# Reordering the opening of an eight-core transformer layer: left sums, statistics, squares and the ring of absolute sums

## The chip, the cores and the metric

The kernel runs on the 8 cores of one Trainium2 chip, two dies of four cores each. Every core takes 2048 of the 16384 tokens and all the weights; nothing is exchanged between cores. The metric is the device time in microseconds of the slowest core. Each core has TensorE (PE; its weight loads are shown apart as PEld), VectorE (DVE), ScalarE (ACT), GpSimd (POOL) and SyncE (SP). Each engine works through its own list of instructions in order and meets the others through semaphores. Here SP does nothing but issue loads, and POOL issues the loads of x and all stores.

## The reference, cut to what matters

```python
xn = layernorm(x)                                  # over 2048 features, eps 1e-5
q, k, v = xn @ Wq.T, xn @ Wk.T, xn @ Wv.T          # each 2048 x 2048
# per token: 16 heads of 128; softmax over the heads of the same token
s = softmax(q k^T / sqrt(128)) v, then @ Wo.T
quantize(w) = clip(round(w / (mean(abs(w)) + 1e-8)), -1, 1)
h = sigmoid(xn @ quantize(w1).T) * (xn @ quantize(w2).T)     # 5632 wide
out = x + s * silu(h @ quantize(w3).T)
```

Two things matter for the change. Nothing can be projected before the layer norm of the tokens is there, and no column of w1 or w2 can be quantized before the mean of |w| over the whole matrix is known: all of w1 and w2 (88 pieces of 1 MB) has to pass through the core once just for two means, before it is loaded again to be multiplied.

## The kernel before, in words

**Products.** Every matrix product is done as 2 x 2 blocks with seven block products in place of eight. The two operands of these are sums of blocks: the left sums (`left_sum`, four VectorE operations on a weight unit in `lb`, L872 to L881) and the right sums (`tsum`, 16 operations on the normalized tokens in `xr`, L839 to L845, semaphore `s_ts`). A sub-unit n has seven positions; slot m = 7n + pos is one product of eight 128x512 matmuls (L733). The PSUM results are carried out by ScalarE copies at positions 0, 2 and 3 (`snapshot`, L1088, L1093, L1098, semaphore `s_snap`) and by VectorE additions at positions 1, 4, 5 and 6 (`combine`, L895 to L910, semaphore `s_cc`). Position 5 of a sub-unit waits for the copy of position 3, because it goes on accumulating in the same bank.

**The order of the work** is a written-out plan, the class `Plan`: for each slot a list of further tasks for TensorE, VectorE, ScalarE and POOL, done behind that slot's product, combine or snapshot, and for SP one list of loads sorted by a key in slots. Engines take these lists strictly in order, so a task that waits holds back everything behind it on that engine.

**The opening.** The tokens are four blocks of 512 (`k` 0 to 3). A block needs its squares on ScalarE (`square`, L1052, eight per block, through two buffers `sq`: square g waits until TensorE has read square g-2), column sums on TensorE (`stats`, L668 and L672), then `stat` on VectorE (six operations, L805 to L817, with a reciprocal of 3.35 us) with `root` on ScalarE between its third and fourth (L1057), then 16 operations of `norm` (L823 scales, L831 shifts, semaphore `s_nd`, 16 a block). Blocks 0 and 1 are normalized ahead of the slots; the weights of unit 0 are cast by ScalarE before that. Blocks 2 and 3 are done inside the slots of the first sub-units, because sub-units 0 to 4 use blocks 0 and 1 alone. The 16 right sums of blocks 2 and 3 stand in slots 19 to 26.

**The weights** of a unit come as two loads of 1 MB into the two buffers `wf` (L499); a load waits until the cast (L1075) of the load two before it is done. A unit of sub-units 0 to 9 serves one sub-unit (7 slots); later ones serve two (14 slots).

**The ring of absolute sums.** The 88 pieces of w1 and w2 pass through five buffers `ab` (L507); ScalarE sums their absolute values (L1125), piece k at slot 34 + (315 - 34)k/88, so one about every 3.2 slots. The buffers lie on memory that the opening uses for x, the squares and the statistics, so the first five loads wait for the opening to be over: for all 32 right sums (`s_ts` at 32). In SP's list the loads of the ring stand 12 slots ahead of their use. The list runs: ..., weight loads 8 and 9 (keys 16, 17), `ab` 0 (22), weight loads 10 and 11 (23, 24), `ab` 1 (25), `ab` 2 (28), weight load 12 (30), `ab` 3 and weight load 13 (31), `ab` 4 (34), `ab` 5 (37), weight loads 14 and 15 (37, 38), ... Weight loads 10 and 11 belong to unit 5, whose casts are ScalarE tasks of slots 29 and 30; 12 and 13 belong to unit 6.

Of the kernel before, what the change touches and what calls it, by code (L numbers as in the profile page):

```python
# [50 lines left out]
class Plan:  # L51
# [50 lines left out]
    def fill(self):  # L102
        units, first, last = self.units, self.first, self.last
        pe, dve, act, pool, sp = self.pe, self.dve, self.act, self.pool, self.sp
# [42 lines left out]
        for k in range(self.nab):  # L147
            at = s0 + (end - s0) * k // self.nab
            act[at].append(("ab", k))
            sp.append((at - 12, ("ab", k)))  # L150
        dve[end + 4].append(("gam", 0))
        pe[end + 5].append(("gam", 0))
        dve[end + 6].append(("gamf", 0))
# [3 lines left out]
        for k in range(48):  # L157
            at = z0 + 5 + (k // 3) * 14 + (0, 3, 6)[k % 3]
# [35 lines left out]
        at = A0 + SET_SLOTS * i3 + 9  # L194
# [24 lines left out]
                    pool[m + a].append(("ost", n, c))  # L219

        pe[1] += [("st", 2, i) for i in range(8)]
        dve[1].append(("stat", 2))
        act[1].append(("root", 2))
        for i in range(8):
            dve[2 + i].append(("norm", 2, i))
        act[5] += [("sq", 3, i) for i in range(4)]
        act[6] += [("sq", 3, i) for i in range(4, 8)]
        pe[8] += [("st", 3, i) for i in range(8)]
        dve[10].append(("stat", 3))
        act[10].append(("root", 3))  # L230
        for i in range(8):
# [19 lines left out]
        at = [z + 1, z + 2, z + 2, z + 3, z + 3, z + 4, z + 4, z + 5] + [z + 6] * 5 + [d0] * 15 + [d0 + 1] * 5 + [d0 + 2] * 11  # L251
# [31 lines left out]
def build_program():  # L283
# [97 lines left out]
    s_nd, s_ts = sem("nd"), sem("ts")  # L381
# [81 lines left out]
    def sync_program(e):  # L463
# [13 lines left out]
        for _, task in pl.sp:  # L477
            if task[0] == "w":
                i = task[1]
# [21 lines left out]
            elif task[0] == "ab":  # L501
                k = task[1]
                if k >= NAB:
                    e.wait_ge(s_abd, k - NAB + 1)
                else:
                    e.wait_ge(s_ts, 32)
                e.dma_start(out=ab[k % NAB][:], in_=d_w["g" if k < 44 else "u"][k % 44]).then_inc(s_ab[k % NAB], 16)  # L507
            elif task[0] in ("ql", "kl", "vl"):
                what, bl = task
                k = what[0]  # L510
                if bl == 0:
                    for i in range(2):
                        e.wait_ge(s_cst[i], 32 * pl.stores[pl.gv0 - 1][i])
                    e.wait_ge(s_abd, pl.nab)
                elif k == "q":
                    e.wait_ge(s_S, 4 * bl)
                elif k == "v":
                    e.wait_ge(s_T, 4 * bl)
                else:
                    e.wait_ge(s_pk, 4 * bl)  # L520
                    if bl >= 2:
                        e.wait_ge(s_aost, 16 * (bl - 1))
                dst, sm = {"q": (qb, s_ql), "k": (nb, s_kl), "v": (vb, s_vl)}[k]
                e.dma_start(out=dst[:].rearrange("p (h i) r -> p h (i r)", i=8),
                            in_=d_qkv[k][:, :, bl * 128:(bl + 1) * 128].rearrange("h p t -> p h t")).then_inc(sm, 16)
            elif task[0] == "aost":
                bl = task[1]
                e.wait_ge(s_pa, 4 * bl + 4)
                e.dma_start(out=d_ao[:, :, bl * 128:(bl + 1) * 128].rearrange("h p t -> p h t"),
                            in_=nb[:].rearrange("p (h i) r -> p h (i r)", i=8)).then_inc(s_aost, 16)  # L530
            elif task[0] == "aol":
                s, r = task[1], task[2]
                e.wait_ge(s_aost, 256)
                e.wait_ge(s_av, 64)
                if s == 0:
                    e.wait_ge(s_w3st, 16 * len(piece_no))
                else:
                    e.wait_ge(s_p, 7 * pl.o0[0])
                h0, n1 = ((0, 0), (8, 0), (8, 1), (0, 1))[r]
                t0 = n1 * 1024 + s * 512  # L540
                e.dma_start(out=aop[s][r][:], in_=d_ao[h0:h0 + 8, :, t0:t0 + 512].rearrange("h p t -> p h t")
                            ).then_inc(s_aol[r], 16)
            elif task[0] == "rl":
                s, r, g = task[1:]
                for i in range(2):
                    e.wait_ge(s_hst[i], 16 * 22)
                if s == 0:
                    e.wait_ge(s_p, 7 * pl.o0[0 if r == 0 else 1])
                else:
                    e.wait_ge(s_p, 7 * (pl.d0[1] - 1) + FREE1[r] + 1)  # L550
                k0, k1 = HALF[g]
                e.dma_start(out=rb[PHYS[s][r]][:, k0:k1, :], in_=d_h[s, r, :, k0:k1, :]).then_inc(s_rl[r][g], 16)
            elif task[0] == "l8":
                b = task[1]
                m = 7 * pl.d0[0] + b
                if b < 8:

                    ul = subs[pl.d0[0] - 1][3]
                    e.wait_ge(s_cast, 2 * prep_of[ul] + 2)
                    e.wait_ge(s_pv, pl.pv0[prep_of[ul]] + 4)  # L560
                    e.wait_ge(s_p, 7 * (pl.d0[0] - 1))
                    e.wait_ge(s_w3st, 16 * len(piece_no))
                else:
                    e.wait_ge(s_p, m - 8 + 1)
                j, pos = (b % 56) // 7, b % 7
                e.dma_start(out=l8[b % 8][:], in_=d_w3p[j, LBLK[pos]]).then_inc(s_l8[b % 8], 16)
# [232 lines left out]
    def vector_program(e):  # L799
        def stat(k):  # L800
            b = st_banks(k)
            if k > 0:
                e.wait_ge(s_vs, 6 * k)
            e.wait_ge(s_stp, 8 * k + 8)
            e.tensor_scalar(out=st0[:], in0=bank[b[0]][:], scalar1=-1.0 / D, scalar2=None, op0=Alu.mult).then_inc(s_vs, 1)  # L805
            e.wait_ge(s_vs, 6 * k + 1)
            e.tensor_tensor(out=st1[:], in0=st0[:], in1=st0[:], op=Alu.mult).then_inc(s_vs, 1)
            e.wait_ge(s_vs, 6 * k + 2)
            e.scalar_tensor_tensor(out=st1[:], in0=bank[b[1]][:], scalar=1.0 / D, in1=st1[:],
                                   op0=Alu.mult, op1=Alu.subtract).then_inc(s_vs, 1)  # L810
            e.wait_ge(s_as, k + 1)
            e.reciprocal(out=st1[:], in_=st1[:]).then_inc(s_vs, 1)
            e.wait_ge(s_vs, 6 * k + 4)
            if k > 1:
                e.wait_ge(s_nd, 16 * (k - 1))
            e.tensor_copy(out=rs16[k % 2][:], in_=st1[:]).then_inc(s_vs, 1)
            e.tensor_tensor(out=mr16[k % 2][:], in0=st0[:], in1=st1[:], op=Alu.mult).then_inc(s_vs, 1)  # L817
# [95 lines left out]
        def norm_block(k):  # L913
            norm_scale(k, 0)
            for i in range(1, 8):
                norm_scale(k, i)
                norm_shift(k, i - 1)
            norm_shift(k, 7)

        e.memset(epsb[:], EPS_LN).then_inc(s_eps, 1)  # L920
        stat(0)
        norm_block(0)
        stat(1)
        norm_block(1)
        for k in range(4):
            left_sum(0, k)
        for k, h in TORD:
            tsum(0, k, h)
        for m in range(pl.nslot + 2):
# [307 lines left out]
```

## Time and profile before

| | us |
|---|---|
| runs, without the profiler | 2749.11, 2753.34, 2864.26 (median 2753.34) |
| profiled execution, its own time | 2735.37 |
| its span, slowest core (core 7) | 2733.8 |
| spans of the others | 2700.3 to 2720.6 |
| TensorE busy, core 7 | 2565.9 (94% of the span) |
| VectorE, ScalarE, POOL busy, core 7 | 1487.8, 1245.5, 393.5 |

All rows below come from that one profiled execution, and where no core is named, from core 7. A span runs from the first to the last instruction of a core; the profiled execution's time lies 1.6 us above the longest span. Idle times in square brackets stand in front of the instruction they delayed, with the work that ended them.

### The profile page before, as it was taken

Reading aid. Unit: us, or ns where it says so; the run is one execution under the profiler, and the core shown is the slowest. Engines: PE = TensorE matmul, PEld = TensorE weight load, DVE = VectorE, ACT = ScalarE, POOL = GpSimd, SP = SyncE. Lnnn points to the kernel's source line nnn. Section 1 sums busy time; section 2 is a strip of 40 time slices with the busy share of each in tenths; the row PEclk is TensorE's granted clock in tenths of the full one; section 3 lists DMA queues with packets and bytes.
Section 4 is the critical chain, followed back from the end, with each engine's and each line's share of the span. In section 5 each row is a group of like instructions: output and inputs, shape, how many; then the busy total and the mean of one; then the engine's idle time right before and its main releaser. Section 6 shows DMA issues by size and latency. Waiting matters only on the chain.

```text
span 2733.8 us, 39473 instructions; the slowest of 8 cores (2700.3 to 2733.8 us)
## 1 busy us (share of the span) xinstructions
PE 2565.9 (94%) x12196; PEld 1162.3 (43%) x12196; DVE 1487.8 (54%) x2296; ACT 1245.5 (46%) x1856; POOL 393.5 (14%) x472
## 2 busy tenths in 40 slices
PE   4779999999999999999999999999899999979998
PEld 1324444444444444444444444444344444434443
DVE  4843333333456656666777776777564643345333
ACT  4336566656466666645555555545344211101111
POOL 1000111111111111111111121221011111101111
PEclk8878999999999999999999999999999999989999
DMA  9479899999467767757888887787689655585552
GB/s 181 114 235 317 285 312 310 312 317 319 154 218 224 241 216 244 225 158 207 222 222 222 229 221 210 209 215 208 207 291 299 224 157 151 156 275 164 152 154 95
DMA packets 277052, 606.45 MB, mean 222 GB/s; under 512 B 145904, under 2 KB 183920, under 8 KB 236656
## 3 DMA queue, kind: packets, MB, share of 16 engines
q1 hardware_dynamic: 217648, 476.76, 57.2%
q0 software_dynamic: 59200, 127.16, 17.4%
q8 instruction: 105, 1.72, 0.3%
q14 instruction: 99, 0.81, 0.1%
HBM read 510.28 MB, written 101.97 MB: 224 GB/s over the span
## 4 chain that ended last, share of the span: by engine, by line
PE 75%; DMA 10%; DVE 7%; issue 5%; ACT 3%; SPq 0%; DVEq 0%; POOL 0%; ACTq 0%; POOLq 0%
PE bank L733 71%; DMA d_w3p<-lb 2%; DMA wf<-wo 1%; DMA xs<-x 1%; DMA rb<-d_h 1%; DMA wf<-wq 1%; DVE lb L861 1%; PE bank L767 1%; DVE eb L982 1%; DMA wf<-wv 1%; DMA wf<-w 1%; PE bank L783 1%; PE bank L763 1%; ACT eb L1141 0%; PE bank L793 0%
## 5 line engine op out<-in xcount | busy, mean ns | idle before, releaser
L733 PE MATMUL bank<-xr,lb 128*128 128x512 f16 x7616 | 1729.2, 387 | 73.9 <-ACT sn L1098 45.0
L733 PEld LDWEIGHTS bank<-xr,lb 128*128 128x128 bf16 x7616 | 744.9, 99 | 973.2 <-issue 200.8
L733 PE MATMUL bank<-rb,l 128*128 128x512 f16 x2464 | 536.3, 381 | 15.7 <-DMA rb<-d_h 15.7
L733 PEld LDWEIGHTS bank<-rb,l 128*128 128x128 fp8e4 x2464 | 241.8, 98 | 310.0 <-issue 22.1
L901 DVE TENSOR_TENSOR sn<-sn,bank 128x512 f32<-128x512 f32 x168 | 115.2, 686 | 371.8 <-PE bank L733 361.8
L1088 ACT COPY sn<-bank 128x512 f32<-128x512 f32 x168 | 98.5, 587 | 472.5 <-PE bank L733 472.0
L1093 ACT COPY sn<-bank 128x512 f32<-128x512 f32 x168 | 98.3, 585 | 268.2 <-PE bank L733 267.9
L872 DVE TENSOR_TENSOR lb<-lb 128x1024 bf16<-128x1024 bf16 x113 | 89.8, 794 | 227.1 <-ACT lb L1075 220.1
L733 PE MATMUL bank<-ao,lb 128*128 128x512 bf16 x896 | 198.1, 382 | 11.1 <-ACT sn L1098 6.1
L1075 ACT CAST lb<-wf 128x2048 bf16<-128x2048 f32 x90 | 171.2, 1902 | 57.3 <-DMA wf<-wq 22.0
L1080 ACT ACTIVATE lbi<-wf,sml 128x2048 int16<-128x2048 f32 x88 | 177.2, 2013 | 0.0
L1125 ACT ACTIVATE ab<-ab 128x2048 f32<-128x2048 f32 x88 | 168.3, 1914 | 0.0
L1098 ACT COPY sn<-bank 128x512 f32<-128x512 f32 x168 | 99.1, 590 | 147.3 <-PE bank L733 147.0
L1170 ACT ACTIVATE th<-cd 128x512 f16<-128x512 f32 x64 | 40.0, 632 | 249.5 <-DVE cd L905 165.2
L733 PEld LDWEIGHTS bank<-ao,lb 128*128 128x128 bf16 x896 | 87.4, 98 | 121.7 <-issue 23.0
L1158 ACT ACTIVATE thb<-cbh 128x512 f16<-128x512 f16 x176 | 111.7, 636 | 48.6 <-DVE cbh L905 48.5
L1141 ACT ACTIVATE eb<-bank,sml 128x128 bf16<-128x128 f32 x256 | 90.7, 371 | 65.3 <-DVE sml L976 65.3
L996 DVE SCALAR_TENSOR_TENSOR thb<-thb,cbh 128x512 f16<-128x512 f16 x176 | 118.4, 693 | 1.1 <-DVE cbh L895 1.0
L895 DVE TENSOR_TENSOR cbb<-sn,bank 128x512 bf16<-128x512 f32 x64 | 43.9, 687 | 131.1 <-PE bank L733 119.9
L1080 ACT ACTIVATE lb2i<-wf,sml 128x2048 int16<-128x2048 f32 (+1 forms) x48 | 89.7, 1870 | 51.6 <-DMA d_w3p<-lb 51.5
L602 POOL DMA_DIRECT2D d_h<-thb x44 | 33.5, 761 | 530.9 <-DVE thb L996 530.9
L1133 ACT ACTIVATE wf<-wf 128x2048 f32<-128x2048 f32 (+1 forms) x48 | 85.2, 1775 | 48.8 <-DMA wf<-w 48.7
(92 smaller groups left out, 2012.8 us busy)
## 6 DMA issues: line engine op xcount, KB each, us to landing
wf<-w SPq DMA_DIRECT2D x152, 1024.0 KB, 6.8
ab<-w SPq DMA_DIRECT2D x88, 1024.0 KB, 14.0
l<-d_w3p SPq DMA_DIRECT2D x112, 352.0 KB, 3.7
wf<-wo SPq DMA_DIRECT2D x32, 1024.0 KB, 7.8
wf<-wq SPq DMA_DIRECT2D x26, 1024.0 KB, 10.0
wf<-w SPq DMA_DIRECT2D x32, 768.0 KB, 7.1
d_h<-thb POOLq DMA_DIRECT2D x44, 512.0 KB, 5.0
wf<-wk SPq DMA_DIRECT2D x16, 1024.0 KB, 16.3
```

The source lines that it names most:

```text
L733: m_ = e.matmul(out=bank[PBANK[pos]][:], lhsT=lt, rhs=rt, start=(q == 0 and pos not in (2, 5)), stop=end, skip_group_check=True)
L872: e.tensor_tensor(out=L[:, 5, 0:w], in0=a11, in1=a21, op=Alu.subtract).then_inc(s_pv, 1)
L901: e.tensor_tensor(out=sn[3][:], in0=sn[1][:], in1=bank[3][:], op=Alu.add).then_inc(s_cc, 1)
L996: e.scalar_tensor_tensor(out=t, in0=t, scalar=1.0, in1=cbh[n % 2][:, c, :], op0=Alu.add, op1=Alu.mult).then_inc(s_hv, 1)
L1075: e.copy(out=L[:, 2 * half:2 * half + 2, :], in_=src[:]).then_inc(s_cast, 1)
L1080: e.activation(out=lbufi(pi)[:, 2 * half:2 * half + 2, 0:w], in_=src[:, :, 0:w], func=Act.Copy, scale=inv[:, col:col + 1]).then_inc(s_cast, 1)
L1088: e.copy(out=sn[0][:], in_=bank[0][:]).then_inc(s_snap, 1)
L1093: e.copy(out=sn[1][:], in_=bank[0][:]).then_inc(s_snap, 1)
L1098: e.copy(out=sn[2][:], in_=bank[2][:]).then_inc(s_snap, 1)
L1125: e.activation(out=ab[k % NAB][:], in_=ab[k % NAB][:], func=Act.Abs, accum_out=gacc[:, k:k + 1]).then_inc(s_abd, 1)
L1141: m_ = e.activation(out=eb[:, g, :], in_=bank[5][:, g * 128:(g + 1) * 128], func=Act.Exp, scale=ISQ, bias=nm2[:, g:g + 1], accum_out=rs[:, ...
L1158: e.activation(out=thb[:, s, HSLOT[c], :], in_=cbh[n % 2][:, c, :], func=Act.Tanh, scale=0.5).then_inc(s_th, 1)
```

## The change

Nothing is added and nothing is removed: the same instructions run with the same shapes. Four groups of tasks change their place at the opening of the kernel, and one wait is on another semaphore.

- VectorE does the four left sums of unit 0 between the normalizing of block 0 and the statistics of block 1, not behind the normalizing of block 1.
- `stat` and `root` of block 2 go from slot 1 to slot 3. The eight `norm` pairs of block 2 go from slots 2 to 9 (one a slot) into slots 3 to 7.
- The eight squares of block 3 go from slots 5 and 6 (four and four) into slots 5 to 8, two each, and the column sums that read them from slot 8 (all eight) into slots 6 to 9, two each.
- The first five loads of the ring wait for `s_nd` at 64 (all four blocks normalized) in place of `s_ts` at 32, and no load of the ring has a key under 25 in SP's list. Only `ab` 0 has one (22); it now stands behind weight loads 10 and 11.

```diff
-            sp.append((at - 12, ("ab", k)))
+            sp.append((max(at - 12, 25), ("ab", k)))
...
         pe[1] += [("st", 2, i) for i in range(8)]
-        dve[1].append(("stat", 2))
-        act[1].append(("root", 2))
+        dve[3].append(("stat", 2))
+        act[3].append(("root", 2))
         for i in range(8):
-            dve[2 + i].append(("norm", 2, i))
-        act[5] += [("sq", 3, i) for i in range(4)]
-        act[6] += [("sq", 3, i) for i in range(4, 8)]
-        pe[8] += [("st", 3, i) for i in range(8)]
+            dve[3 + (i + 1) // 2].append(("norm", 2, i))
+        for i in range(4):
+            act[5 + i] += [("sq", 3, 2 * i), ("sq", 3, 2 * i + 1)]
+            pe[6 + i] += [("st", 3, 2 * i), ("st", 3, 2 * i + 1)]
...
                 else:
-                    e.wait_ge(s_ts, 32)
+
+                    e.wait_ge(s_nd, 64)
                 e.dma_start(out=ab[k % NAB][:], ...
...
         norm_block(0)
+        for k in range(4):
+            left_sum(0, k)
         stat(1)
         norm_block(1)
-        for k in range(4):
-            left_sum(0, k)
```

## Rows read from the trace of the kernel before

**Rows 1.** Spans of the cores, with the mean granted clock of TensorE
```profile
core 4: 2720.6 us, clock 0.976
core 7: 2733.8 us, clock 0.967
```

**Rows 2.** Page, the span in 40 slices: busy share of the DMA engines in tenths
```profile
DMA  9479899999467767757888887787689655585552
```

**Rows 3.** Stretches: length, busy PE, PEld, DVE, ACT, POOL (instructions), PE clock, DMA share, GB/s
```profile
125.00:150.00 25.00, 25.00 (x100) 10.45 (x99) 24.48 (x41) 8.17 (x8) 2.75 (x4) 0.84 0.31 85
...
150.00:175.00 25.00, 10.53 (x37) 4.01 (x36) 7.16 (x12) 6.67 (x6) 1.38 (x2) 0.62 0.82 245
...
200.00:225.00 25.00, 25.00 (x97) 10.33 (x95) 9.21 (x14) 17.95 (x18) 2.53 (x4) 0.81 0.98 314
...
300.00:350.00 50.00, 50.00 (x234) 22.60 (x232) 19.50 (x32) 31.11 (x34) 5.49 (x8) 1.00 0.92 294
```

**Rows 4.** Timeline of PE: start, us, instruction, count, idle time before and what ended it
```profile
87.63 8.75 PE L733 MATMUL bank<-xr,lb 128*128 128x512 f16 x32 [4.81 <-ACT sn L1098]
...
120.69 36.79 PE L733 MATMUL bank<-xr,lb 128*128 128x512 f16 x136 [4.59 <-DVE lb L878]
171.96 16.76 PE L733 MATMUL bank<-xr,lb 128*128 128x512 f16 x56 [14.47 <-ACT sn L1098]
192.01 8.26 PE L733 MATMUL bank<-xr,lb 128*128 128x512 f16 x23 [3.30 <-ACT sn L1098]
```

**Rows 5.** Timeline of ACT, the same columns
```profile
83.85 0.72 ACT L1057 ACTIVATE st<-st,sml 128x512 f32<-128x512 f32 x1 [20.41 <-DVE st L809]
...
97.34 5.79 ACT L1052 ACTIVATE sq<-xs 128x1024 bf16<-128x1024 bf16 x6 [8.11 <-PE bank L672]
...
134.95 1.90 ACT L1075 CAST lb<-wf 128x2048 bf16<-128x2048 f32 x1
...
139.15 1.90 ACT L1075 CAST lb<-wf 128x2048 bf16<-128x2048 f32 x1
...
165.44 1.90 ACT L1075 CAST lb<-wf 128x2048 bf16<-128x2048 f32 x1 [15.68 <-DMA wf<-wq]
```

**Rows 6.** Timeline of SP's queue: the first load of the ring and what follows
```profile
153.45 0.33 SPq L507 DMA_DIRECT2D ab<-w  x1
153.87 0.85 SPq L499 DMA_DIRECT2D wf<-wq  x2
```

**Rows 7.** Timeline of DVE, the columns of rows 4
```profile
49.46 0.69 DVE L805 TENSOR_SCALAR st<-bank 128x512 f32<-128x512 f32 x1 [8.05 <-PE bank L672]
...
67.49 0.68 DVE L872 TENSOR_TENSOR lb<-lb 128x1024 bf16<-128x1024 bf16 x1
...
70.48 0.68 DVE L839 TENSOR_TENSOR xr<-xr 128x1024 f16<-128x1024 f16 x1
...
103.71 0.69 DVE L895 TENSOR_TENSOR cbb<-sn,bank 128x512 bf16<-128x512 f32 x1 [3.05 <-ACT sn L1088]
...
108.39 0.69 DVE L872 TENSOR_TENSOR lb<-lb 128x1024 bf16<-128x1024 bf16 x1 [2.79 <-ACT lb L1075]
...
134.29 1.47 DVE L831 TENSOR_TENSOR xr<-xr,mr 128x1024 f16<-128x1024 f16 x2
```

**Rows 8.** Page, DMA issues: count, KB each, median us from issue to landing
```profile
ab<-w SPq DMA_DIRECT2D x88, 1024.0 KB, 14.0
...
wf<-wq SPq DMA_DIRECT2D x26, 1024.0 KB, 10.0
```

**Rows 9.** Stretches of 5 us where the granted clock changes, the columns of rows 3
```profile
285.00:290.00 5.00, 5.00 (x21) 2.08 (x20) 1.98 (x3) 0.09 (x1) 0.95 (x2) 0.81 0.99 324
...
295.00:300.00 5.00, 5.00 (x25) 2.27 (x24) 1.84 (x4) 4.29 (x4) 0.00 (x0) 1.00 0.61 210
```

**Rows 10.** Core 5, the same die as core 7: one stretch, the columns of rows 3
```profile
200.00:225.00 25.00, 24.03 (x112) 10.63 (x110) 11.36 (x18) 17.44 (x19) 2.74 (x4) 1.00 1.01 325
```

**Rows 11.** First and last matmul of line 763 in 730 to 800 us: attention begins
```profile
L763 PE MATMUL bank<-mkr_sb,mkl_sb x3: 384/384/385, 762.2 to 796.4; 32*128 32x512 bf16 x3
```

## The prediction

> **What bounds the kernel now.** I began with the spans of the cores: core 7 ends last, 13.2 us behind the next, at a slightly lower mean clock [rows 1]. Every row below is of core 7 unless it is named. Then the strip of 40 slices, 68 us each: the DMA engines are full in the first, where the tokens come in, hardly half used in the second, and nearly full from the fourth on [rows 2]. The table of stretches shows what that does to TensorE. From 125 to 150 us it is busy throughout, with the DMA engines at 0.31; from 150 to 175 it is busy for 10.5 of 25 us, while the DMA share jumps to 0.82; at 200 the DMA engines are full at 314 GB/s, and from 300 on TensorE is busy for 50.00 of 50 us at the full clock, 234 matmuls [rows 3]. So whatever is won ahead of 300 us should stay won: behind it TensorE waits for next to nothing, and its work is the same.
>
> The timeline of TensorE names four stops of this head: 4.81 us before 87.63, 4.59 before 120.69, 14.47 before 171.96 and 3.30 before 192.01 [rows 4]. Three of them are put down to a ScalarE copy, but a copy of 0.6 us is no cause; the ScalarE timeline says what held it. The copy before 87.63 stood behind the root of block 2, for which ScalarE had waited 20.41 us; the copies behind 165.44 stood behind a weight cast that had waited 15.68 us for its load [rows 5]. That load is weight load 10. Its buffer had been emptied by the cast of 134.95 to 136.85 [rows 5], but it was issued only at 153.87, directly behind the first load of the ring at 153.45 [rows 6]: SP stood at `ab` 0, waiting for the last right sum, and two weight loads that had nothing to do with it stood behind. Then loads for five megabytes went out almost at once, and load 10 was one of them.
>
> **Left sums.** They cost VectorE 70.48 - 67.49 = 2.99 us between the last normalizing of block 1 and the first right sum, on which TensorE waits. In their new place VectorE had stood idle for 8.05 us before 49.46 [rows 7]; four chained operations of about 0.75 us fit with 5 us to spare, and the casts they read are long done. Gain at the first right sum: 3.0 us. Without that cover they would cost the same 3.0 us there.
>
> **Root of block 2.** It leaves slot 1, so the copy of position 2 goes ahead of it, then the second half of cast 1, then the copy of position 3; TensorE finds that copy made when it reaches position 5. The 4.81 us go, and slot 5 starts about 3.0 + 4.8 = 7.8 us earlier. What is late next is VectorE.
>
> **Squares, column sums and norms of blocks 2 and 3.** VectorE does the same operations as before from slot 1 to the end of the statistics of block 3, but stood idle in them for 3.05 us before 103.71 and 2.79 us before 108.39 [rows 7]. Both waits come from ScalarE, which had stood 8.11 us in the third square of block 3, because TensorE read the first ones only behind slot 8 [rows 5]. With two squares in one slot and their column sums in the next, a square waits for about one product; walking the slots with these durations I find no wait of VectorE until slot 16. So VectorE, and with it the third left sum of unit 2 that ended the 4.59 us stop, comes 3.0 + 3.05 + 2.79 = 8.8 us earlier. The stop itself stays: at slot 16 TensorE still waits for VectorE, about 112 instead of 120.69. The 7.8 us are a part of the 8.8, not added to it. Bounds: 3.0 (the squares only move the waits) and 10.
>
> **Ring.** Two edits. The wait for `s_nd` 64 would end with the last normalizing, at 134.29 + 1.47 = 135.8 in the old times [rows 7], 17.7 before 153.45. But the key 25 puts weight loads 10 and 11 ahead of `ab` 0, and load 11 needs the cast that began at 139.15 to be done, at 141.05 [rows 5]. This is later, so it decides. Less 8.8, the ring opens near 132, and load 10 goes out near 136.9 - 8.8 = 128. The DMA engines then start their long full stretch 153.5 - 132.3 = 21 us earlier, with two loads of 1 MB [rows 8] already delivered, at 314 GB/s another 2 x 1.05 / 0.314 = 6.7 us: a lead of 27.7 us. Queued behind SP's waits are only loads 12 and 13, which wait for the casts of unit 5 (about 143 and 147) anyway; three ring loads ahead of load 12 take 10 us and are through by about 147.
>
> For TensorE: load 10 lands long before ScalarE's slot 29, so the 14.47 us stop goes. TensorE also came out of it slower: the 56 matmuls took 16.76 us [rows 4] where 0.25 us each, 100 in 25 us from 125 on [rows 3], makes 14.0, so 2.8 us more. Together 8.8 + 14.5 + 2.8 = 26.1 us at slot 40, less than the lead of the loads, so these can keep up. The 3.30 us stop I leave as it is: it is again a weight load behind ring loads.
>
> **What the clock takes back.** On core 7 the granted clock was 0.81 until about 290 us and 1.00 behind it: 21 matmuls in 5 us against 25 [rows 9]. If that ends at the same moment, 26 us of work that ran at 25 per 5 us now run at 21: 26 x 0.16 = 4.2 us are given back. Sum: 26.1 - 4.2 = 22 us. Against its own time that is 2735.4 - 22 = 2713 us. The median of the runs, 2753.3, stands 18 us above this execution, and I take the gain off the median: **2731 us**. The likeliest case's own range is a gain of 15 to 32, 2721 to 2738.
>
> **Rivals.**
> *Only the head is won.* If the full stretch of the DMA engines is what counts, and ring loads crowd out weight loads just as before, the stop moves to sub-unit 5 or 6 and the gain is the 8.8 us at slot 16: 2744 us. For it: the DMA share is 0.98 or more from 200 us [rows 3], and a ring load lands 14.0 us after its issue [rows 8]. Against it: the engines lay at 0.31 before 150, and that room is where the loads go.
> *Another core ends last, without the low clock.* Then nothing is given back and the end is set by core 4, 13.2 us earlier: 13.2 + 26 = 39 us, 2714. For it: core 5 of the same die ran at 1.00 through the same stretch [rows 10]. Against it: nothing in the change acts on which cores are held.
> *Slower: the 0.81 clock stays.* A TensorE that no longer stops is held at the lower clock through the projections. In the rows, 97 matmuls in 25 us are 194 in 50, against 234: of each us, 0.171 is lost. From 292 to the start of attention, at 762.2 [rows 11] less 26, 444 us of work would take 535: 91 - 26 = 65 us slower, 2818 us. It decides once the low clock lasts 26 / 0.171 = 152 us beyond 292; up to there the gain is only eaten. Against it: from 300 on the same core ran 234 matmuls in 50 us without a pause at 1.00. The Trainium skill, page "TensorE: Matmul & The Clock Gate", Part 1, speaks for this rival: dense matmuls on three or more cores of a die are to be budgeted at 13/16 of the clock for as long as the load lasts. By that rule the time would be this rival's 2818; the trace shows the step (0.81 on core 7), but not its lasting, and not on core 5.
> *The change moves no end.* The opening is reordered, but some stop that I don't see takes its place: 2753.
>
> **How the numbers follow.** Chances: forecast 0.63; only the head 0.15; another core last 0.12; clock stays 0.05; nothing moved 0.05. Runs of the same kernel differ by some 4 us (2749.11 and 2753.34 in the table), which I add at both ends. The range reaches from the fast rival (2714, less 8 for it and the noise) to the head alone (2744, and 6 more): 2706 to 2750, leaving out about 0.15. Two per cent are 55 us, about what a measurement of this kernel tells from no change. No case gains 55 us: the four stops together are 27 us. Only the clock rival loses as much. Faster 0.03, same 0.92, slower 0.05.
>
> **What would show it.** VectorE: left sums near 42 us, no idle time around 104 and 108. TensorE: no stop before slot 5, a stop of some 5 us ending near 112, none of 14 us. SP: weight loads 10 and 11 ahead of the first ring load, that one near 132. DMA: a share over 0.9 from about 135 us. Attention starts near 740 on a core held at 0.81 until 290. It would be wrong if weight casts wait 10 us or more for their loads in sub-units 5 to 9, if the low clock lasts beyond 300, or if the lead seen at 300 us is gone at the start of attention.

## The result and the profile after

The changed kernel took 2722.89 us in the median of 18 runs, the kernel before 2751.23 us in the median of 18 runs beside them; 2731 was forecast. The ratio is 0.9923, with a 95% interval of 0.9893 to 0.9952: a gain of 13 to 29 us, 21 in the middle, where 22 were forecast (runs in which a whole die was slowed are left out of ratios, and of medians called undisturbed). A change of less than 2% counts as none here; by its interval it is a gain.

The profiled execution of the changed kernel was a poor one: 2749.54 us, set by core 5 alone. The median span of its eight cores is 2717.5 us, against 2717.8 in the profile of before: this pair of profiles shows what the change does to the opening, but no gain at the end.

The spans of its cores with their mean granted clock (those of before are [rows 1]):

```profile
core 5: 2748.0 us, clock 0.960
core 6: 2715.1 us, clock 0.971
core 7: 2700.1 us, clock 0.973
```

Core 7, which ended last before, now ends 33.7 us earlier than it did. Why core 5 is late is told at the end.

The timeline of TensorE on core 5, the columns of [rows 4]:

```profile
72.86 8.76 PE L734 MATMUL bank<-xr,lb 128*128 128x512 f16 x34 [0.39 <-DVE xr L842]
...
111.82 51.49 PE L734 MATMUL bank<-xr,lb 128*128 128x512 f16 x192 [5.93 <-DVE lb L879]
...
170.26 30.11 PE L734 MATMUL bank<-xr,lb 128*128 128x512 f16 x108 [6.95 <-ACT sn L1099]
```

Against [rows 4]: the stop of 4.81 us before slot 5 is gone. The stop before slot 16 ends at 111.82, not 120.69. From there TensorE runs 24 products (x192) without a stop, right through slot 33, where it stood 14.47 us before; the next stop is at slot 40 and has grown from 3.30 to 6.95 us. Slot 40 starts at 170.26, not 192.01.

VectorE, the left sums of unit 0 and the last shift ahead of the first right sum (compare 67.49 and 70.48 in [rows 7]):

```profile
39.96 0.68 DVE L873 TENSOR_TENSOR lb<-lb 128x1024 bf16<-128x1024 bf16 x1
...
65.44 1.49 DVE L832 TENSOR_TENSOR xr<-xr,mr 128x1024 f16<-128x1024 f16 x2
67.03 0.69 DVE L840 TENSOR_TENSOR xr<-xr 128x1024 f16<-128x1024 f16 x1
```

The left sums lie at 39.96, and the first right sum follows straight behind the last shift.

SP's queue (compare [rows 6]):

```profile
62.71 69.87 SPq L499 DMA_DIRECT2D wf<-wq  x8
132.67 1.89 SPq L508 DMA_DIRECT2D ab<-w  x3
142.76 0.33 SPq L499 DMA_DIRECT2D wf<-wq  x1
143.18 0.42 SPq L508 DMA_DIRECT2D ab<-w  x1
146.96 0.33 SPq L499 DMA_DIRECT2D wf<-wq  x1
```

Weight loads 10 and 11 are the last of the eight ahead of the ring, which opens at 132.67 instead of 153.45. The two single loads behind are 12 and 13.

Stretches of core 5, the columns of [rows 3]:

```profile
125.00:135.00 10.00, 10.00 (x39) 4.13 (x38) 9.48 (x16) 5.26 (x5) 1.38 (x2) 0.81 0.57 167
135.00:150.00 15.00, 15.00 (x58) 6.20 (x57) 13.31 (x22) 7.16 (x7) 1.38 (x2) 0.81 0.99 283
150.00:175.00 25.00, 18.05 (x64) 7.06 (x63) 6.92 (x12) 9.25 (x9) 1.38 (x2) 0.73 1.00 312
```

The DMA engines are full from 135 us, as they had been only from about 154; in 150 to 175 TensorE works 18.05 us, not 10.53.

### The profile page after: what moved, and what is told of

Same layout as the page of the kernel before. It is cut to its first block, busy times and chain, and to the rows that moved or that the text cites. A ratio compares the mean times of both kernels' runs of the same rounds, so it can differ in the third digit from the quotient of the medians.

```text
span 2748.0 us, 39473 instructions; the slowest of 8 cores (2697.2 to 2748.0 us)
## 1 busy us (share of the span) xinstructions
PE 2592.4 (94%) x12196; PEld 1169.7 (43%) x12196; DVE 1490.4 (54%) x2296; ACT 1245.5 (45%) x1856; POOL 394.3 (14%) x472
## 4 chain that ended last, share of the span: by engine, by line
PE 73%; DMA 12%; DVE 6%; issue 5%; ACT 3%; SPq 1%; DVEq 0%; POOL 0%; ACTq 0%; POOLq 0%
PE bank L734 70%; DMA d_w3p<-lb 3%; DMA wf<-wo 2%; DMA rb<-d_h 1%; DMA wf<-wk 1%; DMA xs<-x 1%; DMA wf<-w 1%; DVE lb L862 1%; DMA wf<-wq 1%; PE bank L768 1%; DMA wf<-wv 1%; DVE eb L983 1%; ACT eb L1142 1%; PE bank L784 1%; PE bank L764 1%
## 5 line engine op out<-in xcount | busy, mean ns | idle before, releaser
L734 PE MATMUL bank<-xr,lb 128*128 128x512 f16 x7616 | 1752.1, 390 | 62.0 <-ACT sn L1099 34.0
```

Of the source, the lines that this page charges most:

```text
L734: m_ = e.matmul(out=bank[PBANK[pos]][:], lhsT=lt, rhs=rt, start=(q == 0 and pos not in (2, 5)), stop=end, skip_group_check=True)
```

## The experiments

The two halves of the change, the head (left sums, root, squares) and the ring, can be done apart, and so can the two edits of the ring and two of the three parts of the head; the left sums were not run alone. Where a single trace had to be read for all cores, I took from it the start of the ScalarE copy of position 0 in each sub-unit and the median of that over the eight cores. In us, counted from the traces; only in the rows that say so were cores held at 0.81 of the clock in sub-units 5 to 9:

| kernel | sub-unit 4 | 6 | 10 | 20 | 48 | 136 | median span |
|---|---|---|---|---|---|---|---|
| before (the profile of the rows; cores 6 and 7 held) | 147.1 | 198.8 | 257.2 | 379.0 | 721.0 | 1951.6 | 2717.8 |
| before again (r_before) | 147.3 | 200.0 | 258.9 | 381.7 | 727.4 | 1959.1 | 2732.7 |
| head only (e1) | 137.7 | 190.3 | 249.8 | 373.7 | 721.3 | 1952.4 | 2727.4 |
| ring only (e2) | 147.1 | 186.0 | 245.8 | 370.9 | 719.8 | 1954.4 | 2726.6 |
| order without earlier wait (e3) | 137.7 | 184.2 | 243.7 | 369.4 | 716.2 | 1951.5 | 2723.4 |
| earlier wait without order (e4b) | 137.5 | 175.7 | 234.0 | 359.9 | 707.9 | 1943.8 | 2715.2 |
| the change again (r_after) | 137.9 | 177.5 | 236.1 | 362.2 | 714.2 | 1944.5 | 2710.7 |
| the change, all cores held (profile after) | 139.8 | 177.0 | 236.7 | 366.8 | 715.2 | 1942.9 | 2717.5 |
| four pieces early (e8) | 137.4 | 174.8 | 235.1 | 357.4 | 704.9 | 1942.3 | 2715.7 |
| ring spread out (e9b) | 139.0 | 171.7 | 220.8 | 349.6 | 697.7 | 1933.0 | 2700.4 |

The rows come from several chips: e1 to e4 from one, r_before, r_after, e4b, e8 and e9b from a second; e6, e7 and e9 ran on a third. How much one kernel differs from profile to profile can be read from two that were profiled twice. The two of before differ by 1.7 us at sub-unit 10, 6.4 at 48, 7.5 at 136 and 15 in the median span; e4_wait (234.8, 704.1, 1935.3 and 2706.4) and e4b by 0.8, 3.8, 8.5 and 9. A smaller difference between two rows shows nothing.

### Head and ring apart

**e1_head**, the changed kernel with both ring edits undone:

```diff
-            sp.append((max(at - 12, 25), ("ab", k)))
+            sp.append((at - 12, ("ab", k)))
...
-                    e.wait_ge(s_nd, 64)
+                    e.wait_ge(s_ts, 32)
```

> The change without its two ring edits (the ring waits for s_ts at 32 again and ab 0 stands at key 22). Theory (the head and SP's list each give their own part): TensorE is released at slot 16 near 112, as in the changed kernel; the ring opens 8.8 us earlier than before, near 144.6, ahead of weight loads 10 and 11, so the 14 us stop in sub-unit 4 stays, some 8.8 us earlier; gain 7 to 9 us, ratio near 0.997. Rival (what counts is the moment at which the DMA engines are full, whatever the order of the loads): the same gain, as the ring opens the same 8.8 us earlier; the two part in e3 and e4. Third theory (the gain of the whole change comes from the head alone): 21 us, ratio 0.992.

Measured: 0.9935 (0.9894 to 0.9977), an interval that holds the theory (0.997) and the third theory (0.992) alike. The trace parts them. TensorE of core 1, then its SP queue:

```profile
113.07 26.34 PE L734 MATMUL bank<-xr,lb 128*128 128x512 f16 x112 [5.93 <-DVE lb L879]
...
164.94 13.83 PE L734 MATMUL bank<-xr,lb 128*128 128x512 f16 x56 [17.82 <-ACT sn L1099]
...
145.84 0.33 SPq L508 DMA_DIRECT2D ab<-w  x1
146.25 0.85 SPq L499 DMA_DIRECT2D wf<-wq  x2
```

The head moves slot 16 and the ring forward; the long stop stays, with two weight loads behind the first load of the ring as in [rows 6]. On the eight cores that stop is 14.8 to 18.3 us.

**e2_ring**, the kernel before with the two ring edits alone (the two lines above the other way round).

> The kernel before with the two ring edits alone. Theory: TensorE is released at slot 16 near 120.7 as before, weight load 10 goes out near 137, the ring opens near 141, no 14 us stop in sub-unit 4; gain 14 us (14.5 + 2.8 less 16% for the low clock), ratio near 0.995. Rival (DMA engines full earlier is all): ring 12.4 us earlier plus two loads of 3.3 us, gain 19 us, ratio 0.993. Third theory (head alone): no gain, ratio 1.000.

Measured: 0.9945 (0.9916 to 0.9975); only the third theory (1.000) lies outside. TensorE of core 3, then its SP queue:

```profile
121.61 26.98 PE L733 MATMUL bank<-xr,lb 128*128 128x512 f16 x112 [4.59 <-DVE lb L878]
...
178.05 13.98 PE L733 MATMUL bank<-xr,lb 128*128 128x512 f16 x56 [10.31 <-ACT sn L1098]
...
141.19 2.13 SPq L507 DMA_DIRECT2D ab<-w  x3
```

The long stop at slot 33 goes without any help from the head. What is left is a stop of 10.31 us at slot 40. At sub-unit 10 head (-9.1) and ring (-13.1) add up to the whole change (-22.8) within 0.6 us.

### Which ring edit does it

**e3_key** keeps the new order and restores the old wait:

```diff
-                    e.wait_ge(s_nd, 64)
+                    e.wait_ge(s_ts, 32)
```

> The changed kernel with the old semaphore: the ring waits for s_ts at 32, but stands behind weight loads 10 and 11 (key 25). Theory (SP's order decides, not the moment the ring opens): the ring opens near 144.6, 12 us later than in the changed kernel; weight loads 10 and 11 go out near 128 and 132, so no 14 us stop in sub-unit 4; the time is within 4 us of the changed kernel, ratio to before near 0.993. Rival (the moment the DMA engines are full decides): 12 us are lost against the changed kernel, ratio near 0.9965.

Measured: 0.9943 (0.991 to 0.9976). TensorE of core 0, then SP:

```profile
113.29 26.45 PE L734 MATMUL bank<-xr,lb 128*128 128x512 f16 x112 [5.93 <-DVE lb L879]
...
179.17 13.85 PE L734 MATMUL bank<-xr,lb 128*128 128x512 f16 x56 [17.76 <-ACT sn L1099]
...
146.06 1.28 SPq L508 DMA_DIRECT2D ab<-w  x3
147.43 1.93 SPq L499 DMA_DIRECT2D wf<-wq  x1
```

Weight loads 10 and 11 are no longer caught, and the stop only moves: 17.76 us at slot 40. Now load 12 stands behind the waiting ring load, at 147.43. Sub-unit 10 starts 7.6 us later than with the whole change. By that the theory (at most 4) missed, and so did the rival (12); the ratio holds both. The order alone is worth about half of the ring's part at sub-unit 10 (6.1 of 13.7 us).

**e4_wait** and, on another chip, **e4b_wait** keep the earlier wait and restore the old order:

```diff
-            sp.append((max(at - 12, 25), ("ab", k)))
+            sp.append((at - 12, ("ab", k)))
```

e4_wait:

> The changed kernel with the old key: ab 0 stands ahead of weight loads 10 and 11 (key 22), but waits for s_nd at 64 only. Theory: the ring opens near 127 when the last norm of block 3 is done, weight load 10 is free at 128 anyway and is held for nothing; no 14 us stop; within 3 us of the changed kernel, ratio near 0.992. So either ring edit would do alone, if e3 comes out as expected too. Rival (the moment the DMA engines are full decides): 5 us faster than the changed kernel, ratio near 0.990.

The two kernels again, r_after and r_before, and e4b_wait, on one chip:

> The changed kernel once more, for its clock: in its first profile all eight cores were granted 0.81 from about 120 to about 280 us, in the kernel before only two were. Theory (the low clock comes and goes by itself): in this run fewer cores are held, sub-unit 10 starts near 230, as in e4, and the time is 5 us or more below a run in which all are held. Rival (the denser start of the changed kernel brings the low clock on): all eight cores are held again, from about 120.

> The kernel before once more, for a profile beside that of the changed kernel on the same chip. Theory (the low clock comes and goes by itself): the same number of held cores as the changed kernel here, give or take; sub-unit 10 starts at 254 to 261 as before. Rival (the change brings it on): none or two cores held here, all eight in the changed kernel.

> The kernel of e4 (ab 0 at key 22, wait for s_nd at 64), timed again, since only two of its runs could be used. Theory (either ring edit does): within 3 us of the changed kernel, ratio near 0.992. Rival (what counts is how early the DMA engines are full): 5 us faster than the changed kernel, ratio 0.990.

Measured: e4_wait has two undisturbed times (2713.5 and 2733.1 us) and no ratio. e4b_wait 0.9883 (0.9839 to 0.9927), beside the changed kernel again (r_after) at 0.9903 (0.9868 to 0.9938). The kernel before again (r_before) has one undisturbed time, 2739.59 us. In neither repeat was a core held at the lower clock; sub-unit 10 of r_after came at 236.1, not near 230. SP of core 3 of e4b_wait:

```profile
128.30 0.33 SPq L508 DMA_DIRECT2D ab<-w  x1
128.72 3.51 SPq L499 DMA_DIRECT2D wf<-wq  x2
```

With the wait on the normalizings, `ab` 0 goes at 128.30 and holds weight load 10 back by nothing that matters. e4b is up to sub-unit 48 as far on as the whole change or further (2.1 us at sub-unit 10; the 6.3 at 48 are no more than the two profiles of before differ), e4_wait stands beside it at sub-unit 10 (234.8), and the intervals of the ratios lie over each other. So the wait alone carries the ring's gain, and the key of 25 adds nothing that these runs can tell.

### What in the head gives the gain

**e6_root** is the kernel before with the statistics, root and norms of block 2 moved alone; **e7_sq** the kernel before with the squares and column sums of block 3 moved alone.

```diff
-        dve[1].append(("stat", 2))
-        act[1].append(("root", 2))
+        dve[3].append(("stat", 2))
+        act[3].append(("root", 2))
         for i in range(8):
-            dve[2 + i].append(("norm", 2, i))
+            dve[3 + (i + 1) // 2].append(("norm", 2, i))
```

```diff
-        act[5] += [("sq", 3, i) for i in range(4)]
-        act[6] += [("sq", 3, i) for i in range(4, 8)]
-        pe[8] += [("st", 3, i) for i in range(8)]
+        for i in range(4):
+            act[5 + i] += [("sq", 3, 2 * i), ("sq", 3, 2 * i + 1)]
+            pe[6 + i] += [("st", 3, 2 * i), ("st", 3, 2 * i + 1)]
```

> The kernel before with one part of the head alone: statistics and root of block 2 in slot 3, its norms in slots 3 to 7. Theory (each part frees the wait that is named for it): the 4.8 us stop before slot 5 goes, so slot 5 starts near 83, and slot 16 starts some 4 to 5 us earlier than 120.7, near 116, since the squares of block 3 still hold ScalarE until slot 8. Rival (VectorE's order decides, the root is a symptom): slot 16 stays at 119 to 121.

> The kernel before with another part of the head alone: squares of block 3 two a slot in slots 5 to 8, their column sums in slots 6 to 9. Theory: the 4.8 us stop before slot 5 stays, VectorE's idle times of 3.05 and 2.79 us near 104 and 108 go, slot 16 starts 5.8 us earlier, near 115. Rival (the squares only move the waits): slot 16 stays at 119 to 121.

Measured, one undisturbed time each: 2740.9 and 2739.1 us, which for effects of this size says nothing; the traces do. I took the time from the start of slot 2, TensorE's first product that reads right sums, to the end of its stop before slot 16. The two rows on TensorE's timeline, of r_before (core 4, with the row behind its long stop, which is used below), then of e6 (core 7), e7 (core 0) and r_after (core 7):

```profile
72.97 1.01 PE L733 MATMUL bank<-xr,lb 128*128 128x512 f16 x2 [10.13 <-DVE xr L841]
...
122.08 26.82 PE L733 MATMUL bank<-xr,lb 128*128 128x512 f16 x112 [4.59 <-DVE lb L878]
...
174.03 14.36 PE L733 MATMUL bank<-xr,lb 128*128 128x512 f16 x56 [17.92 <-ACT sn L1098]
```

```profile
72.26 1.01 PE L733 MATMUL bank<-xr,lb 128*128 128x512 f16 x2 [10.34 <-DVE xr L841]
...
115.39 36.06 PE L733 MATMUL bank<-xr,lb 128*128 128x512 f16 x136 [6.07 <-DVE lb L878]
```

```profile
71.63 1.01 PE L733 MATMUL bank<-xr,lb 128*128 128x512 f16 x2 [10.03 <-DVE xr L841]
...
118.56 15.66 PE L733 MATMUL bank<-xr,lb 128*128 128x512 f16 x64 [2.87 <-DVE lb L878]
```

```profile
70.26 1.01 PE L734 MATMUL bank<-xr,lb 128*128 128x512 f16 x2 [7.73 <-DVE xr L842]
...
113.40 26.66 PE L734 MATMUL bank<-xr,lb 128*128 128x512 f16 x112 [5.93 <-DVE lb L879]
```

The stretches are 49.1 us before, 43.1 with the root's group moved alone, 46.9 with the squares alone, 43.1 with all; on the eight cores 48.59 to 49.59, 43.13 to 43.16, 46.15 to 47.10 and 43.13 to 43.15. The move of the root's group gives the whole 6.0 us; the squares alone give 2.2, and nothing on top of it. So e6 came as its theory had it (115.39 for 116), and e7 missed (2.2 us for 5.8). The statistics and norms of block 2 moved with the root, and no run parts the three; that it is the root is read from the waits. ScalarE says why. The squares of block 3 in r_before and in e6:

```profile
98.73 5.79 ACT L1052 ACTIVATE sq<-xs 128x1024 bf16<-128x1024 bf16 x6 [8.63 <-PE bank L672]
```

```profile
90.57 5.79 ACT L1052 ACTIVATE sq<-xs 128x1024 bf16<-128x1024 bf16 x6 [2.56 <-PE bank L672]
```

The third square waits for the column sums behind slot 8. Once the root no longer stops TensorE, slot 8 comes earlier by itself, the wait falls from 8.63 to 2.56 us with the squares where they were, and VectorE's idle times that [rows 7] shows before 103.71 and 108.39 are gone on every core of e6. In e7 the first of them is gone too, but the second is 3.5 to 4.0 us in place of 2.79: most of the wait is only moved.

### Is the lead of the loads what counts

If every microsecond of lead were carried on, loading more of the ring earlier should win more. **e8_early** loads the first two pieces as soon as blocks 0 and 1 are normalized, two more at about 121 us into the same two buffers, and sums the four at slots 18, 19, 25 and 26; the places of the five buffers and their turns are changed with it.

```diff
-            at = s0 + (end - s0) * k // self.nab
+            at = (18, 19, 25, 26)[k] if k < 4 else s0 + (end - s0) * (k - 4) // (self.nab - 4)
...
-            sp.append((max(at - 12, 25), ("ab", k)))
+            sp.append(((2.5, 2.6, 17.5, 17.6)[k] if k < 4 else max(at - 12, 25), ("ab", k)))
...
-                    e.wait_ge(s_nd, 64)
+                    e.wait_ge(s_nd, 32 if k < 2 else 64)
```

> The changed kernel with four pieces of the ring moved into the time in which the DMA engines lie idle: pieces 0 and 1 go into the memory of block 1's tokens as soon as block 1 is normalized (s_nd at 32, near 67 us) and are summed at slots 18 and 19, pieces 2 and 3 follow into the same buffers near 122 us and are summed at slots 25 and 26; the other 84 are spread over the same slots as the 88. Theory of the forecast (the lead of the loads is what is carried): four megabytes less behind 133 us, 4 x 3.3 = 13 us more lead; of these 5 to 13 us show in the time, ratio to before 0.988 to 0.990. Rival (past 133 us TensorE and ScalarE decide, not the loads): no faster than the changed kernel, or slower by the 2 us of a sum in front of a copy.

Measured: 0.9884 (0.9827 to 0.994), against 0.9903 for the change on the same chip: the ratio is the theory's, but its interval holds the rival's too. TensorE of core 1:

```profile
169.53 14.72 PE L736 MATMUL bank<-xr,lb 128*128 128x512 f16 x56 [10.65 <-ACT sn L1101]
```

For this stage the theory fell: with four pieces less to load the stop at slot 40 is the same as in r_after (10.47; over the cores 7.1 to 11.6 us against 6.1 to 11.6), and sub-unit 10 starts 1.0 us earlier. Three loads of the ring still go out at 131.47 ahead of weight loads 12 and 13, so that these meet the same crowd as before. By sub-unit 48 9.3 us are gained in that trace, not much more than two profiles of one kernel differ there; whether some of it reaches the end stays open.

**e9_even** tests what is left as a cause, the demand in sub-units 5 to 9, where each sub-unit takes a weight unit of its own: eight pieces early, only five in that stage, the rest from slot 70 on, with buffers and waits changed as in e8. **e9b_even** is the same kernel on the chip of r_after.

```diff
-            at = s0 + (end - s0) * k // self.nab
+            if k < 8:
+                at = (10, 10, 15, 15, 18, 18, 25, 25)[k]
+            elif k < 13:
+                at = 34 + 7 * (k - 8)
+            else:
+                at = 70 + (end - 70) * (k - 13) // (self.nab - 13)
...
+            sp.append(((2.5, 2.6, 10.5, 10.6, 16.5, 16.6, 17.5, 17.6)[k] if k < 8 else max(at - 12, 25), ("ab", k)))
```

> The changed kernel with eight pieces of the ring summed early (two at a time in the memory of block 1's tokens, sums at slots 10, 15, 18 and 25, loads from 68 us on), only five pieces in slots 34 to 69, where every weight unit serves one sub-unit, and the other 75 evenly over slots 70 to 315. Theory (it is the demand for loads in sub-units 5 to 9 that holds TensorE: per sub-unit two weight loads, 2.2 ring loads and a store of half a megabyte, 4.9 MB or 15 us at 320 GB/s, against 12.1 us of matmuls): with 0.7 ring loads the demand is 3.9 MB or 12 us, sub-unit 6 starts near 165 and sub-unit 10 near 215, against 178 and 236 in the changed kernel; ring demand past slot 70 rises to 305 GB/s, so little is given back; 15 to 30 us faster than the changed kernel, ratio to before 0.978 to 0.985. Rival (the lead of the loads decides, and it is eaten by the later slots): sub-unit 10 gains, but attention starts no earlier than in the changed kernel; ratio 0.990.

> The kernel of e9 once more. In its first profile all eight cores were granted 0.81 from 119 to between 270 and 283 us, and TensorE did not stop once between slot 16 and attention. Theory (loads no longer hold TensorE, so the low clock now costs in full): where the cores are held again, the same ratio of about 0.992 and sub-unit 10 near 228; where they are not, sub-unit 10 near 212 to 215, 15 to 25 us faster than e9's first run against its own kernel before, ratio 0.980 to 0.986. Rival (loads still bound it, the low clock hid that): sub-unit 10 near 228 and ratio 0.992 with either clock.

Measured: 0.9925 (0.9894 to 0.9955) and 0.9897 (0.9839 to 0.9955). By the ratios it can't be told from the change: e9 missed the 0.978 to 0.985 of its theory, and the rival's 0.990 lies in the interval. The traces: TensorE of core 7 in e9, where all cores were held at 0.81 from about 120 to about 283 us, and of core 1 in e9b, where none was:

```profile
112.22 148.00 PE L741 MATMUL bank<-xr,lb 128*128 128x512 f16 x561 [5.92 <-DVE lb L886]
```

```profile
164.50 37.81 PE L741 MATMUL bank<-xr,lb 128*128 128x512 f16 x168 [3.74 <-ACT sn L1106]
```

Held, TensorE has not one stop in 148 us; at the full clock small stops remain. Sub-unit 10 starts at 220.8, 15.3 us before that of r_after though later than the 212 to 215 I expected. With e8 this points to the demand of the stage, not the lead at its start, as what sets the stops in sub-units 5 to 9. It does not show it: e9 has more pieces early as well as fewer in the stage, and fewer in the stage alone was not run. Attention starts at 729.5 us in e9b and at 743.7 in r_after (medians of the cores), against the rival, which had it no earlier; of the 15.3 us, 11.5 are left at sub-unit 136.

## Why the prediction was right, and where it was not

**Left sums (3.0): right.** The gap between the end of block 1's normalizing and the first right sum is gone; slot 2, the first product that reads right sums, came 2.7 us earlier in r_after (core 7) than in r_before (core 4). The stop that this shortens, 10.13 us before slot 2 in r_before, is not among the four that the prediction lists.

**Root, squares (8.8 in all at slot 16): the sum right, the cause wrong.** Slot 16 moved from 120.69 to 111.82, 8.9 us. But the step "the squares only move the waits" as the lower bound, with 3.05 + 2.79 credited to the squares, column sums and norms, had it the wrong way round. I noted rightly that ScalarE's square waited for slot 8, and did not ask what made slot 8 late: it was the 4.81 us stop behind the root. The move of the root's group removes VectorE's two idle times with the squares in their old place; moving the squares is worth nothing once it is done.

**Ring (14.5 and 2.8): the mechanism right, one term mis-sized.** Opening (132.67 for 132), order and the loss of the 14 us stop came as written; e1 to e3 show that it is the ring's doing. The term that failed is "the 3.30 us stop I leave as it is", and with it "so these can keep up": it grew to 6.95 us, and in r_after to 10.47, from 5.12 in r_before. Slot 40 came 193.51 - 170.00 = 23.5 us earlier in r_after than in r_before (core 4 there, with the two stops at 174.03 and 193.51), not 26.1:

```profile
193.51 14.85 PE L733 MATMUL bank<-xr,lb 128*128 128x512 f16 x56 [5.12 <-ACT sn L1098]
```

```profile
170.00 13.60 PE L734 MATMUL bank<-xr,lb 128*128 128x512 f16 x56 [10.47 <-ACT sn L1099]
```

The two casts of unit 6 on ScalarE of core 5, and load 13 in the chain of waits, there and then in the profile of before:

```profile
156.91 1.90 ACT L1076 CAST lb<-wf 128x2048 bf16<-128x2048 f32 x1 [1.32 <-DMA wf<-wq]
...
165.74 1.90 ACT L1076 CAST lb<-wf 128x2048 bf16<-128x2048 f32 x1 [5.95 <-DMA wf<-wq]
```

```profile
146.96 18.71 DMA wf<-wq
```

```profile
171.29 16.12 DMA wf<-wq
```

Load 13, issued at 146.96 behind four loads of the ring, took 18.71 us to land, while the prediction counted only until the ring loads ahead of load 12 are "through". The median of 10.0 [rows 8] is over all 26 such loads; load 13 itself had taken 16.12 us before the change. In both kernels it goes out as TensorE comes to slot 33 (171.29 and 171.96 before), and slot 40 has to wait for it. So two things lengthen the stop: the load lands 2.6 us later than before, and TensorE, which is no longer slowed behind the long stop, is at slot 40 sooner. The 2.8 us counted as a gain at slot 33 are taken back there. In the repeats the load takes 15.5 and then 18.9 us, TensorE needs 2.1 us less for slots 33 to 39 (below), and the stop grows by 5.35 us, about the sum of the two. The slow restart, too, has a face: behind its long stop core 4 of r_before was granted 0.50 of the clock, 1.2 GHz, and four us later 1.00 (columns of [rows 3]), 56 matmuls in 14.36 us where r_after (core 7, from 184.07 on) needs 12.25 for as many at 1.00, 2.1 us for the 2.8 of the forecast:

```profile
175.00:177.00 2.00, 2.00 (x7) 0.62 (x5) 1.15 (x2) 0.68 (x2) 0.00 (x0) 0.50 1.01 340
...
179.00:181.00 2.00, 2.00 (x11) 0.91 (x10) 1.36 (x3) 0.00 (x0) 0.00 (x0) 1.00 1.00 266
```

**"Whatever is won ahead of 300 us should stay won": partly wrong.** In the traces of r_after and r_before the lead is 22.8 us at sub-unit 10, 19.5 at 20 and 13.2 at 48; in the first pair of profiles, where all cores of the changed kernel were held, 20.5, 12.2 and 5.8. The row I argued from, 50.00 of 50 us busy at 300 [rows 3], shows that TensorE did not wait then, not that it would not wait if it came earlier; and "0.98 or more from 200 us" overlooks shares of 0.92 in [rows 3] and 0.61 in [rows 9]. Core 1, which wasn't held, from 350 to 400 us in r_before and then r_after (columns of [rows 3]):

```profile
350.00:400.00 50.00, 50.00 (x233) 22.55 (x232) 18.52 (x29) 31.20 (x34) 5.95 (x9) 1.00 0.99 322
```

```profile
350.00:400.00 50.00, 46.33 (x208) 20.23 (x206) 14.76 (x23) 28.77 (x32) 5.01 (x8) 0.97 1.00 301
```

The DMA engines are full in both, and the kernel that came earlier now stands for 3.7 of the 50 us. The other cores show it too: in these 50 us TensorE was busy for 48.88 to 50.00 in r_before and for 45.56 to 49.55 in r_after, in the first pair for 50.00 on every core and for 47.67 to 50.00. I read it as a stage that runs at the speed of its loads and holds up a TensorE that comes earlier; no run changes the loads of this stage alone, so that cause is argued, not shown. At the end of the profiled runs 22.0 us of the median span stand between the two; the last 7 of them lie behind sub-unit 136, where I have not traced them, and spans of one kernel differ by as much from core to core, and by twice as much between the two profiles of before.

**Clock (-4.2): the price is there, but no longer seen at sub-unit 48.** From sub-unit 10 to 12 the held run of the changed kernel took 29.4 us, r_after 24.5: the price is 4.9 us. By sub-unit 48 the two are level, 715.2 and 714.2. The kernel of e9, held, and e9b, not held, differ by 7.6 us at sub-unit 10, 9.2 at 20 and 2.6 at 48. That fits a slower TensorE that has fewer loads to wait for, but two profiles of one kernel differ by as much at 48, so it is not shown.

So two steps missed, with opposite signs: 9.6 us of lead were lost between sub-units 10 and 48 of the repeats, where no loss was forecast, and the 4.2 us of the clock can't be found at 48. That the 22 us came out is in part luck: at sub-unit 136 the repeats stand 14.6 us apart, and what is added behind it was not traced. The noise was also taken too small, at 4 us: 15 of the 18 runs of the kernel before spread over 34.

**The signs.** Attention on core 7, held as in the forecast, came at 735.5 (near 740 was written):

```profile
L764 PE MATMUL bank<-mkr_sb,mkl_sb x4: 384/385/385, 735.5 to 786.8; 32*128 32x512 bf16 x4
```

This sign says less than it seems to: core 7 was the last of the eight before (762.2 [rows 11]) and is the first now. In the median of the cores attention starts at 746.0 us against 750.6 in this pair, and at 743.7 against 757.6 in the repeats, so that the lead has shrunk to 4.6 and 13.9 us but is not gone. The DMA share from 135 to 150 is 0.99, VectorE's idle times of 104 and 108 are gone, and the weight casts of units 5 to 9 wait at most 7.0 us for a load on any core of the profile after and 8.2 on any of r_after. One of the three signs of being wrong did come, in the profiled execution: the low clock lasted beyond 300 us, to about 338 on cores 2 and 3, and came back on cores 4 and 5.

**The rivals.** "Only the head" (2744) describes e1, at an undisturbed median of 2737.8, not the change: a later stop did grow, but by 4 to 5 us, not 14. "The change moves no end" fell with the ratio. "Another core, not held" gives 2714, a gain of 39 us: r_after had no core held, with an undisturbed median of 2725.6, but neither had r_before, so the repeats do not test it as it was put; the gain of r_after by its ratio is 17 to 36 us. "The 0.81 clock stays" was not the case for the change as such, though a piece of it came, in the profiled execution.

## What was not expected of the hardware

What decides which cores are held at the lower clock is not settled. In the profiles 2 of 8 cores were held with the kernel before, all 8 with the changed one (six from about 120 us on, cores 2 and 3 from about 178); in the repeats on another chip none was with either, so the change alone does not bring the hold on. On the third chip 2 cores were held with e7, 4 with e6 and all 8 with e9: where cores are held at all, a denser opening may hold more of them. That it does is not shown. The stretch 200 to 225 us of the changed kernel, core 0 of the profile after and core 1 of r_after:

```profile
200.00:225.00 25.00, 25.00 (x97) 10.37 (x96) 10.88 (x17) 14.37 (x15) 2.74 (x4) 0.81 0.98 299
```

```profile
200.00:225.00 25.00, 22.50 (x104) 9.83 (x102) 8.94 (x15) 14.04 (x15) 2.74 (x4) 1.00 1.00 307
```

Held, TensorE has no stop and does 97 matmuls; at 1.00 it stops for 2.5 us and does 104. On cores 4 and 5 of the profile after the hold came back from about 410 to 570 us. Core 5, then core 6, whose clock was granted in full:

```profile
410.00:460.00 50.00, 50.00 (x193) 20.73 (x192) 13.75 (x21) 25.98 (x29) 5.40 (x8) 0.81 0.91 291
```

```profile
410.00:460.00 50.00, 49.47 (x230) 22.08 (x229) 17.78 (x28) 31.30 (x35) 5.51 (x8) 1.00 0.99 313
```

37 of 230 matmuls lost per 50 us make (37/230) x 160 = 26 us over that stretch, most of the 33 us by which core 5 ended behind core 6 (core 4, held as long, ended 14 behind it). The price that the slower rival named is thus real, but for one pair of cores and 160 us. The Trainium skill, page "TensorE: Matmul & The Clock Gate", Part 1, puts the whole die at 13/16 while the load lasts. The level agrees (0.81); the extent does not here: two cores of a die held and two not in 410 to 460, and the full clock granted under 49.47 of 50 us of matmuls. What picks the cores stays open.

## What to carry to other kernels

When a wait on one engine explains a stop, go on asking what made its releaser late, until a step that doesn't wait; two idle times that look like separate terms may have one cause, and moving one part alone shows it. On a queue that issues in order, let each load wait for the earliest event that frees its memory, because everything behind it waits too; but price the landing of the next loads at the crowd they will meet, not at the median over all of them. And before calling time won for good, look at the stage behind on a core that runs at the full clock: if its DMA engines are full, part of the lead may be given back there.
